# Expert outputs drained tile by tile, a new plan of expert pieces, and gate weights also in PSUM

### What does this kernel compute?

```python
scores = jnp.einsum('bsd,de->bse', x, gate_w) + gate_b
probs = jax.nn.softmax(scores, axis=-1)
topk_vals, topk_idx = jax.lax.top_k(probs, TOP_K)
mask = jnp.sum(jax.nn.one_hot(topk_idx, NUM_EXPERTS, dtype=probs.dtype), axis=-2)
masked = probs * mask
masked = masked / (jnp.sum(masked, axis=-1, keepdims=True) + 1e-09)
h = jax.nn.gelu(jnp.einsum('bsd,edh->ebsh', x, w1) + b1[:, None, None, :], approximate=False)
y = jnp.einsum('ebsh,ehd->ebsd', h, w2) + b2[:, None, None, :]
out = jnp.einsum('bse,ebsd->bsd', masked, y)
```

### What does the change do?

- The drain of an expert's output scales one 128x512 tile, adds it, and goes on to the next, in the order 2, 0, 1. The semaphores y_scale and y_read now count tiles, three a drain.
- The next expert's gate row, which uses the bank of tile 2, waits for that tile's sum alone; the first second-layer pieces for tiles 0 and 1 wait for their own.
- ScalarE's copy of a gate row waits until the three scalings of the drain before are done, since these read the gate row's buffer.
- PACE is replaced. At three places the count is the same as before (40, 125 and 210 pieces); between them pieces move, and before it all 250 were done at entry 137 of 141, now at the last.
- The gate weights before the mask are written twice, into SBUF (gp) and into PSUM (gq), and the comparisons read one operand from each.

```diff
--- before.py
+++ after.py
@@ -113,8 +113,9 @@
         gp, gate_out = (spare[:, 0, i * TT * NE:(i + 1) * TT * NE].rearrange("p (t e) -> p t e", e=NE) for i in range(2))
         gr, gi = (spare[:, 0, (8 + i) * TT:(9 + i) * TT] for i in range(2))
         cgt = spare[:, 1, 0:TT * NE * NE].rearrange("p (t e f) -> p t e f", e=NE, f=NE)
-        score, gs, ge, rank = (banks(PO)[:, i * TT * NE:(i + 1) * TT * NE].rearrange("p (t e) -> p t e", e=NE) for i in range(4))
-        ceq = banks(PO)[:, 16 * TT:32 * TT].rearrange("p (t e f) -> p t e f", e=NE, f=NE)
+        score, gs, ge, rank, gq = (banks(PO)[:, i * TT * NE:(i + 1) * TT * NE].rearrange("p (t e) -> p t e", e=NE)
+                                   for i in range(5))
+        ceq = banks(PO)[:, 20 * TT:36 * TT].rearrange("p (t e f) -> p t e f", e=NE, f=NE)
         pt = sb("pt", [P, L])
         wq_sb = ring[:].rearrange("p r n -> p (r n)")[:, 0:CT * 3 * C].rearrange("p (t m n) -> p t m n", t=CT, m=3)
 
@@ -199,7 +200,7 @@
         out_done = sem("out_stored")
 
         CONST_LOADS = 7
-        GN_STEPS, SPLIT_STEPS, GATE_STEPS, GATE_SCORES = 12, 5, 14, 3
+        GN_STEPS, SPLIT_STEPS, GATE_STEPS, GATE_SCORES = 12, 5, 15, 3
         THIRDS, HALVES = ((0, 342), (342, 683), (683, L)), ((0, HALF), (HALF, L))
         SUM_PE = 2
         ROW_N, DT_N, SUM_N, FOLD_N = 6, 8, 4, 2
@@ -209,17 +210,18 @@
         SIDE = T_GATE + 4
         KV_PARTS = (0, 2, 3, 5, 7, TT, TT)
         T_PAIR, PIECES = T_GATE + 2, 2 * CT - 1
-        PACE = (3, 4, 5, 9, 11, 13, 14, 16, 18, 20, 22, 24, 25, 27, 29, 30, 32, 34,
-                35, 37, 40, 41, 43, 45, 46, 48, 50, 51, 53, 55, 57, 59, 61, 63, 64, 66,
-                68, 70, 71, 73, 75, 77, 79, 81, 84, 85, 87, 89, 91, 93, 95, 97, 99, 100,
-                102, 104, 105, 107, 108, 110, 111, 113, 114, 116, 117, 119, 120, 122, 125, 126, 128, 130,
-                131, 133, 135, 136, 138, 140, 142, 144, 146, 148, 149, 151, 153, 155, 157, 159, 160, 162,
-                164, 166, 169, 170, 172, 174, 176, 178, 180, 182, 184, 185, 187, 189, 190, 192, 194, 196,
-                198, 199, 201, 203, 204, 206, 208, 209, 210, 211, 213, 215, 216, 218, 220, 221, 223, 225,
-                227, 229, 231, 233, 234, 236, 238, 240, 242, 246, 250, 250, 250, 250, 250)
+        PACE = (3, 4, 5, 9, 11, 13, 15, 17, 19, 21, 24, 25, 28, 29, 32, 33, 34, 36,
+                38, 39, 40, 41, 43, 45, 46, 48, 50, 51, 53, 55, 57, 59, 61, 63, 65, 67,
+                69, 71, 73, 75, 77, 79, 81, 83, 84, 87, 89, 90, 93, 94, 96, 99, 100, 102,
+                104, 106, 108, 109, 111, 113, 114, 115, 117, 119, 120, 121, 123, 124, 125, 126, 128, 130,
+                131, 133, 135, 136, 138, 140, 142, 144, 146, 148, 150, 152, 154, 155, 158, 159, 161, 163,
+                165, 167, 168, 170, 172, 174, 176, 178, 180, 182, 184, 185, 188, 189, 191, 193, 194, 196,
+                198, 200, 202, 204, 205, 206, 208, 209, 210, 211, 213, 215, 216, 218, 220, 221, 223, 225,
+                227, 228, 229, 230, 232, 233, 235, 236, 238, 239, 240, 241, 245, 247, 250)
         SSM_PLACES = ((0, slice(0, L), (PH, NH)), (1, slice(0, L), (PY, NH)), (2, slice(0, HALF), (PO,)),
                       (2, slice(HALF, L), None))
         E_B = NE * NH
+        DRAIN = (CT - 1,) + tuple(range(CT - 1))
         PAIRS_B = E_B * PAIRS
 
         block = ctx.enter_context(nc.Block())
@@ -394,7 +396,7 @@
                 sp.dma_start(spare[:], image(b)).then_inc(xres_full, 16)
 
             def store(b):
-                sp.wait_ge(y_read, b * E_B + (E_B + 1))
+                sp.wait_ge(y_read, (b + 1) * (E_B * CT) + 1)
                 sp.dma_start(out[bass.ds(b, 1)].rearrange("b (t p) l -> p (b t) l", p=P), x1[:]).then_inc(out_done, 16)
 
             def group_blocks():
@@ -780,6 +782,8 @@
 
             def gate_row(b, ec):
                 act.wait_ge(gbc_full, b * E_B + (ec + 1))
+                if b * E_B + ec:
+                    act.wait_ge(y_scale, (b * E_B + ec) * CT)
                 act.activation(gbc[:], banks(PY + CT - 1), ACT.Copy).then_inc(gbc_copy, 1)
 
             def activate(b, q):
@@ -1128,16 +1132,17 @@
                 gate_step(b, 4, dve.tensor_reduce(gr, ge, AX.X, ALU.add))
                 gate_step(b, 5, dve.reciprocal(gi, gr))
                 gate_step(b, 6, dve.tensor_tensor(gp, ge, each(gi), ALU.mult))
-                other = gp.unsqueeze(2).broadcast_to([P, TT, NE, NE])
+                gate_step(b, 7, dve.tensor_tensor(gq, ge, each(gi), ALU.mult))
+                other = gq.unsqueeze(2).broadcast_to([P, TT, NE, NE])
                 own = gp.unsqueeze(3).broadcast_to([P, TT, NE, NE])
 
-                gate_step(b, 7, dve.tensor_tensor(cgt, other, own, ALU.is_gt))
-                gate_step(b, 8, dve.tensor_tensor(ceq, other, own, ALU.is_equal))
-                gate_step(b, 9, dve.tensor_tensor(ceq, ceq, low_sb[:].unsqueeze(1).broadcast_to([P, TT, NE, NE]), ALU.mult))
-                gate_step(b, 10, dve.tensor_tensor(ceq, cgt, ceq, ALU.add))
-                gate_step(b, 11, dve.tensor_reduce(rank, ceq, AX.X, ALU.add))
-                gate_step(b, 12, dve.scalar_tensor_tensor(out=ge, in0=rank, scalar=1.5, in1=gp, op0=ALU.is_lt, op1=ALU.mult))
-                gate_step(b, 13, dve.tensor_reduce(gr, ge, AX.X, ALU.add))
+                gate_step(b, 8, dve.tensor_tensor(cgt, other, own, ALU.is_gt))
+                gate_step(b, 9, dve.tensor_tensor(ceq, other, own, ALU.is_equal))
+                gate_step(b, 10, dve.tensor_tensor(ceq, ceq, low_sb[:].unsqueeze(1).broadcast_to([P, TT, NE, NE]), ALU.mult))
+                gate_step(b, 11, dve.tensor_tensor(ceq, cgt, ceq, ALU.add))
+                gate_step(b, 12, dve.tensor_reduce(rank, ceq, AX.X, ALU.add))
+                gate_step(b, 13, dve.scalar_tensor_tensor(out=ge, in0=rank, scalar=1.5, in1=gp, op0=ALU.is_lt, op1=ALU.mult))
+                gate_step(b, 14, dve.tensor_reduce(gr, ge, AX.X, ALU.add))
                 gate_step(b, GATE_STEPS, dve.tensor_scalar(gr, gr, 1e-9, None, ALU.add))
                 dve.reciprocal(gi, gr).then_inc(g_norm, 1)
                 dve.wait_ge(g_norm, b * 2 + 1)
@@ -1149,15 +1154,14 @@
 
                 dve.wait_ge(pair_used, g * PAIRS + (PAIRS + RING))
                 dve.wait_ge(gbc_copy, g + 1)
-                y, t = banks(PY, CT).rearrange("p (t n) -> p t n", t=CT), x1[:, :, chunk * HALF:(chunk + 1) * HALF]
-                for o in range(CT):
-                    ins = dve.scalar_tensor_tensor(out=y[:, o, :], in0=y[:, o, :], scalar=b2_sb[:, o, ec // NH:ec // NH + 1],
-                                                   in1=gbc[:], op0=ALU.add, op1=ALU.mult)
-                ins.then_inc(y_scale, 1)
-                dve.wait_ge(y_scale, g + 1)
-
-                dve.wait_ge(y_read, g + 1)
-                dve.tensor_tensor(t, t, y, ALU.add).then_inc(y_read, 1)
+                for i, o in enumerate(DRAIN):
+                    y, t = banks(PY + o), x1[:, o, chunk * HALF:(chunk + 1) * HALF]
+                    dve.scalar_tensor_tensor(out=y, in0=y, scalar=b2_sb[:, o, ec // NH:ec // NH + 1],
+                                             in1=gbc[:], op0=ALU.add, op1=ALU.mult).then_inc(y_scale, 1)
+                    dve.wait_ge(y_scale, g * CT + (i + 1))
+
+                    dve.wait_ge(y_read, g * CT + (i + 1))
+                    dve.tensor_tensor(t, t, y, ALU.add).then_inc(y_read, 1)
 
             def side(b, m, part):
 
@@ -1488,7 +1492,7 @@
                     if m == 0:
 
                         pe.wait_ge(acc_done, b * (K * N * CT) + (K * N * CT + CT))
-                        pe.wait_ge(y_read, b * E_B + 1)
+                        pe.wait_ge(y_read, b * (E_B * CT) + 1)
                         for s in range(NH):
                             norm_mean(PY, acc, s)
                     if m == 1:
@@ -1524,7 +1528,8 @@
 
             def gate_row(ec, e, chunk):
 
-                pe.wait_ge(y_read, ec + 1)
+                if ec:
+                    pe.wait_ge(y_read, (ec - 1) * CT + 2)
                 pe.matmul(banks(PY + CT - 1), ident[0:NE, e:e + 1].broadcast_to([NE, P]),
                           gt[:, chunk * HALF:(chunk + 1) * HALF], start=True, stop=True).then_inc(gbc_full, 1)
 
@@ -1535,6 +1540,8 @@
                 if p == 0 and o == CT - 1:
 
                     pe.wait_ge(gbc_copy, ec + 1)
+                elif p == 0 and ec:
+                    pe.wait_ge(y_read, (ec - 1) * CT + (o + 3))
                 for s in range(2):
                     mm = pe.matmul(banks(PY + o), w2[:, s, o * P:(o + 1) * P], hid[:, p % 2, s, :],
                                    start=(p == 0 and s == 0), stop=(p == PAIRS - 1 and s == 1))
```

### What does the profiler show before the change?

One profiled execution on the slowest core, in us unless ns is written; L12 is line 12 of the kernel. 1 busy time (PEld: TensorE's weight loads), 2 busy tenths in 40 slices (PEclk: granted clock), 3 DMA queues, 4 the chain that ended last, 5 costly groups with the idle time before them and its releaser, 6 DMA issues.

```text
span 4275.9 us, 26856 instructions
## 1 busy us (share of the span) xinstructions
PE 3467.7 (81%) x9129; PEld 1617.1 (38%) x9240; DVE 3215.1 (75%) x2030; ACT 2017.5 (47%) x2105; POOL 3023.8 (71%) x1422
## 2 busy tenths in 40 slices
PE   5666666477998999487998997688999895899999
PEld 2222222145334334154343342363333332644443
DVE  5999999989888888989888889898888894100000
ACT  2434344354665657455655565455656553211111
POOL 3888788789888889798888898798889893000000
PEclk8777778778999999688999998798999997999999
DMA  2111111111232223112232232112222231012222
GB/s 81 54 44 50 44 44 60 50 35 57 99 102 94 94 97 104 59 40 79 97 108 82 98 114 84 45 62 80 94 99 98 94 106 36 23 52 74 74 76 72
DMA packets 79409, 316.22 MB, mean 74 GB/s; under 512 B 9245, under 2 KB 16285, under 8 KB 79273
## 3 DMA queue, kind: packets, MB, share of 16 engines
q1 hardware_dynamic: 79272, 314.51, 21.8%
HBM read 306.55 MB, written 7.93 MB: 74 GB/s over the span
## 4 chain that ended last, share of the span: by engine, by line
PE 36%; DVE 29%; ACT 16%; issue 10%; POOL 8%; DMA 0%; SPq 0%; DVEq 0%; POOLq 0%; another core or an unknown queue 0%; ACTq 0%
DVE h L1017 17%; PE ps L1521 12%; PE ps L1539 11%; ACT ps L653 6%; DVE dbu L1002 6%; POOL h L512 5%; POOL acc L533 3%; ACT L653 3%; PE ps L1253 3%; ACT hid L792 2%; PE ps L1385 2%; ACT L792 2%; PE ps L1417 2%; PE ps L1438 1%; DVE ps L1154 1%
## 5 line engine op out<-in xcount | busy, mean ns | idle before, releaser
L1017 DVE TENSOR_TENSOR_SCAN h<-ps,dbu 128x1024 f32<-128x1024 f32 x768 | 1756.5, 2287 | 198.2 <-ACT ps L653 151.9
L512 POOL TENSOR_TENSOR h<-h,cbc 128x1024 f32<-128x1024 f32 (+1 forms) x768 | 1522.1, 1987 | 441.9 <-DVE h L1017 440.0
L653 ACT ACTIVATE ps<-dt,ch 128x1024 f32<-128x1024 f32 x768 | 858.7, 1118 | 1427.3 <-DVE h L1017 1425.3
L533 POOL TENSOR_TENSOR acc<-acc,h 128x1024 f32<-128x1024 f32 x602 | 1425.7, 2381 | 103.3 <-DVE h L1029 71.4
L1539 PE MATMUL ps<-hid,ring 128*128 128x512 f32 x2304 | 1090.6, 614 | 5.4 <-issue 2.1
L1521 PE MATMUL ps<-xln,ring 128*128 128x512 f32 x2304 | 1044.8, 597 | 27.3 <-ACT dt L643 17.7
L1002 DVE TENSOR_TENSOR dbu<-dtu,ps 128x1536 f32<-128x1536 f32 (+2 forms) x576 | 898.4, 1560 | 118.8 <-PE ps L1350 107.6
L1539 PEld LDWEIGHTS ps<-hid,ring 128*128 128x128 f32 x2304 | 450.8, 197 | 544.1 <-issue 520.2
L1521 PEld LDWEIGHTS ps<-xln,ring 128*128 128x128 f32 x2304 | 438.9, 192 | 549.5 <-issue 517.1
L792 ACT ACTIVATE hid<-ps,b_sb 128x512 f32<-128x512 f32 x384 | 254.5, 685 | 447.0 <-PE ps L1521 445.2
L1385 PE MATMUL ps<-h,ident 128*128 128x512 f32 x512 | 351.9, 828 | 102.2 <-POOL h L512 102.2
(11 more groups left out here) (135 smaller groups left out, 2132.3 us busy)
## 6 DMA issues: line engine op xcount, KB each, us to landing
ring<-in_wpk SPq DMA_DIRECT2D x192, 768.0 KB, 4.2
cbc<-c_rows SPq DMA_DIRECT2D x256, 512.0 KB, 3.7
spare<-in_x SPq DMA_DIRECT2D x7, 1536.0 KB, 8.3
out<-x SPq DMA_DIRECT2D x4, 1536.0 KB, 7.5
ring<-qk_rows SPq DMA_DIRECT2D x4, 576.0 KB, 5.9
ring<-in_wqkv SPq DMA_DIRECT2D x4, 576.0 KB, 6.9
tmp<-in_gmat SPq DMA_DIRECT2D x4, 448.0 KB, 3.4
u<-in_x SPq DMA_DIRECT2D x1, 1536.0 KB, 8.1
```

Of the source, the lines that this page charges most:

```text
L512: pool.tensor_tensor(h[:, j, first:], h[:, j, first:], cbc[:, n % 2, first:], ALU.mult).then_inc(hc_done, 1)
L533: pool.tensor_tensor(acc[:, j, :], so_far[:, j, :], h[:, j, :], ALU.add).then_inc(acc_done, count)
L653: act.activation(banks(DA, 2), dt[:, k % 2, j, :], ACT.Exp, scale=nega[:, j, n + k * N:n + k * N + 1]).then_inc(da_done, 1)
L1017: dve.tensor_tensor_scan(rev(h[:, j, :], k), rev(banks(DA, 2), k), rev(dbu[:, n % 2, j, :], k), 0.0, ALU.mult, ALU.add).then_inc(scan_done, 1)
```

### What were the times without the change?

| what | value |
|---|---|
| median of 3 runs | 4280.6 us (4278.68 to 4281.6) |
| profiled execution | 4277.73 us, span 4275.9 us |
| busy over the span | PE 81%, DVE 75%, POOL 71%, ACT 47% |
| mean granted clock | 0.894 |
| chain that ended last | PE 36%, DVE 29%, ACT 16%, issue 10%, POOL 8% |

### Did it help?

New time over old: 1.0025, so close to no change.

The kernel after takes 4290.31 us, the median of 11 runs (4287.63 to 4292.69), against 4278.94 us (4277.19 to 4281.6) of the kernel before: a ratio of 1.0025 with a 95% interval of 1.0017 to 1.0033, 11.4 us slower. The prediction said faster, 4267 us.

A forecast was written before the change was run, and what follows sets the result against it. VectorE, the busiest engine, was taken to set the pace in the scans beside layer 1. 8 + 1 + 0.4 - 14 - 4 - 5 = about -13.6 us gave 4267 us, 8 times in 10 between 4245 and 4285.

The forecast's parts named there:

- Drain by tiles costs 4.1 us instead of 3.77: VectorE's time per drain, estimated 0.33 us more with three sums for one; +8 us over 24 drains beside a scan.
- Some 28 us of TensorE's 34.2 us of stalls go, and half reaches VectorE: TensorE's 14 waits for a whole drain, 2.4 us each, shrink by some 2 each; half counted for VectorE, -14 us.
- The last drain of image 3 moves behind the last scan, -4 us: Image 3's last drain goes into 15.81 us in which VectorE is idle behind the last scan: -4 us.
- The more even plan gives by guess -5 us over the three scans: New plan in the scans beside layer 1, with no crowding at each image's end: -5 us, a guess.
- The strongest way to the other side: TensorE's stalls slack; longer drains and pieces moved forward delay scans: 8 to 15 us slower, about 4291; chance of slower 0.13.

### Why was the prediction wrong?

**Main cause.** The kernel after is 11.4 us slower because of its new table PACE. With that table alone the kernel took 4304.79 us, 25.2 us more than before; with the drain by tiles alone it took 4260.67 us, 18.9 us less. Together, and with the second gate product, they give 4290.31 us. The two do not simply add up to 6.3 us. One reason shows in slots 24 to 27: each change shortens the same stretch, from 61.6 us to 59.3 with the drain alone and to 55.6 with the table alone, and with both it stays at 55.6.

**How the table costs time.** Pieces of the experts stand between the scan's own work in the queues of TensorE, ScalarE and VectorE, at thirds of a slot (one state of the scan, 64 to an image). What stands in a third delays the scan's work behind it. A hidden pair's first layer comes in two halves of six matmuls each, and two GELUs follow. In slots 28 and 44 the new table puts both halves into the middle third: TensorE runs 12 matmuls (5.31 us) ahead of the row of B that VectorE waits for, and ScalarE's two GELUs with a table load of 1.28 us on either side come ahead of the next decay. In slot 44 that made VectorE wait 0.92 us for the row and 1.23 us for the decay, and the slot took 14.2 us instead of 12.0. Moving that one piece in two slots of the kernel with the faster drain cost 11.3 us over three images; moving it back in those two slots, and one more piece out of slot 48, took 17.1 us off the kernel after. The end of the table, where the last drain went from slot 62 to slot 63, costs more: with the old end alone the kernel after took 4282.21 us, 8.1 less.

Over the whole of the three scans the waits say the same. VectorE's wait for rows of B between 1000 and 3480 us is 70.8 us in the kernel before, 56.0 with the drain alone and again 70.2 with the table added; its wait for decays is 137.1, 137.0 and 143.6 us.

The Trainium skill, "PSUM — Partial Sum Buffer", section "Engine vs sequencer instructions", says that the queues of ScalarE and VectorE are strict first-in first-out and that TensorE's matmuls start in program order. The trace agrees: the row of B at 2389.92 us, which needs nothing of the experts, starts behind the 12 hidden matmuls that stand ahead of it.

**What stays open.** Against the kernel with the drain alone, the slots from 28 on are 35 us longer in the kernel after. If the two repairs add, 17.1 and 8.1 us, some 10 us are left. They are in slots that were not tried one by one. Slots 32, 36, 37, 46 and 53 are each 1.8 to 2.9 us longer in images 1 and 2, and only slot 53 has both halves newly in one third; in slot 36 the new table takes them apart. So halves in one third are the shown cause in slots 28 and 44 and not a rule for the whole table, which has one such third fewer than the old one (19 against 20).

**"Drain by tiles costs 4.1 us instead of 3.77".** Right. At the end of image 1's scan in the kernel after it ran from 1736.81 us to the next scan at 1740.98, 4.17 us, and with the drain by tiles alone slots with a drain and no gate row, such as 34, 51 and 62, grew by 0.4 us.

**"Some 28 us of TensorE's 34.2 us of stalls go, and half reaches VectorE".** The mechanism was right and the share too small. With the drain alone the stalls fell from 34.2 to 12.2 us (22 us), and the kernel gained 18.9 us net of about 24 times 0.4 = 10 us of longer drains, so that by this estimate some 29 us came back to VectorE, more than TensorE's stalls themselves. VectorE's wait for rows of B fell by 14.8 us. That a late gate row holds back all that stands behind it, and not only itself, fits this but is argued; where the other half came from was not read out row by row.

**"The last drain of image 3 moves behind the last scan, -4 us".** It moved, and slot 62 of image 3 went from 15.0 to 12.4 us. Slots 59 to 62 together went from 54.2 to 51.7 us: slots 60 and 61 grew by 1.6 us, and slot 59 fell from 14.0 to 12.5, which it also did in two runs that kept the old end of the table, so that part is not the drain's. The same move in images 1 and 2 puts the drain right ahead of the next image's first scan, in slot 63, where VectorE is busy 15.0 of 15.8 us already. There slot 62 fell by 2.6 us and slot 63 grew by 5.1, to 20.9; slots 60 and 61, whose thirds the new end also changed, grew by some 2.6 us. The prediction counted the one good case and not the two bad ones: the new end as a whole lost 8.1 us where it had -4.

**"The more even plan gives by guess -5 us over the three scans".** This is the step that failed, by 30 us. It was argued from the counts at a few marks, and not from what a third of a slot then holds. The plan's first part, up to slot 23, is good: alone in the kernel before it gave 19.9 us (4259.68 us), since it puts the first drain into slot 23 and the gate row finds its bank free in slot 24, so that slots 24 to 27 took 55.6 instead of 61.6 us. The rest of the table gave all of that back and more: with it, and still with the drain of before, the kernel took 4304.79 us, 45.1 more.

**"The strongest way to the other side".** This was the case in which TensorE's stalls are slack and the longer drains and the pieces moved forward delay the scans. It named 4291 us, and 4290 us came, but the number is luck: the run with the drain alone shows that the stalls were no slack, since taking 22 us of them away made the kernel 18.9 us faster. Its other part, that pieces moved forward delay the scans, was nearer to the cause. In the two slots that were tried it is not that more pieces are done, but the third in which they stand.

**The busy sum misled.** VectorE had 12.3 us more work and the kernel took 11.4 us longer. That agreement is chance: with the drain alone VectorE has 10.6 us more work (3225.7 us), and the kernel is 18.9 us faster.

### What carries over to other kernels?

When two streams of work share in-order queues, judge a new interleaving by the contents of each slot and not by how evenly the counts rise: write out what stands ahead of each hand-over, and compare the slots' lengths of the two traces, since here eleven of the 16 slots whose contents both tables share kept their length within 0.1 us (image 2, drain by tiles in both). The other five did not, so the slots ahead have to be looked at too. A changed step and a new schedule that come together are timed apart: here one gave 18.9 us and the other took 25.2. Two placements paid here: a hand-over of the main stream (the row of B) between two long pieces of the other (the two hidden halves, in slots 28 and 44), and a drain a slot ahead of the gate row that waits for it (slot 24).

### What did the runs show of the hardware?

- A switch of ScalarE's table costs 1.28 us in these traces, and the next function starts behind it at once: a load at 2390.82 us, the decay at 2392.12. The Trainium skill, "ScalarE: Activation LUTs", section "What ACT_TABLE_LOAD costs", gives 1283 ns for the load, which agrees, and 1380 ns of draining beside it. The trace differs there: the load at 2390.82 us starts 0.01 us after the GELU before it ends (2390.12 + 0.69), and the measurement decides.
- A comparison of 128x128 elements on VectorE with its output and both operands in SBUF took 0.92 us while GpSimd worked beside it and 0.29 us once GpSimd was done, in one kernel (the one before, gate of the first and of the last image). The slow one ended 0.15 us after the GpSimd multiply beside it (1073.42 + 1.27 = 1074.69 us):

```profile
1073.42 1.27 POOL L512 TENSOR_TENSOR h<-h,cbc 128x512 f32<-128x512 f32 x1 [1.45 <-DVE h L1017]
...
1073.92 0.92 DVE L1134 TENSOR_TENSOR spare<-spare 128x128 f32<-128x128 f32 x1
...
3752.80 0.29 DVE L1134 TENSOR_TENSOR spare<-spare 128x128 f32<-128x128 f32 x1
```

With one operand in PSUM, in the kernel after, it took 0.29 us in the mean of all four, three of them beside GpSimd (group of VectorE by shape: busy us and mean ns, then idle us before):

```profile
L1139 DVE TENSOR_TENSOR spare<-ps,spare 128x128 f32<-128x128 f32 x4 | 1.2, 291 | 0.1
```

That is worth 1.8 us of VectorE in all (3.0 against 1.2), less 0.8 us that the extra product takes; the gate step was not run alone. That GpSimd's own accesses are what slows the SBUF form is argued from these rows, and was not tested.
